# Six joint output parts kept by ScalarE in dead memory and added by VectorE behind the last steps

**Trace summary.** How to read it: one execution, slowest core, us unless ns; L and a number is a source line. 1 busy time by engine, 2 the same in 40 slices (tenths; PEclk the granted TensorE clock), 3 DMA queues, 4 the chain that set the end, 5 groups by cost and what they waited for, 6 DMA issues and landing times. The chain is left out here.

```text
span 449.4 us, 8800 instructions; the slowest of 8 cores (446.0 to 449.4 us)
## 1 busy us (share of the span) xinstructions
PE 417.6 (93%) x3012; PEld 313.8 (70%) x3012; DVE 360.9 (80%) x494; ACT 265.4 (59%) x455; POOL 243.4 (54%) x228
## 2 busy tenths in 40 slices
PE   0399999999999999998998999999999999999996
PEld 0278777677767667776876877767777766776684
DVE  2686879799999679999555677979999967999943
ACT  1458877566657668556212787766665766745620
POOL 1104668566636668865225466856663665766510
PEclk9999999999999999999999999999999999999999
DMA  7400399997999899999600039998899987988874
GB/s 200 129 1 2 78 232 214 222 209 179 203 206 227 176 223 215 216 238 223 134 0 0 1 90 230 222 201 209 177 214 198 225 182 174 208 197 201 201 181 134
DMA packets 26780, 76.09 MB, mean 169 GB/s; under 512 B 4720, under 2 KB 5744, under 8 KB 26736
## 3 DMA queue, kind: packets, MB, share of 16 engines
q1 hardware_dynamic: 22992, 68.72, 67.4%
q10 hardware_dynamic: 3744, 6.82, 6.8%
HBM read 10.51 MB, written 2.10 MB: 28 GB/s over the span
## 5 line engine op out<-in xcount | busy, mean ns | idle before, releaser
L894 POOL TENSOR_SCALAR probs<-probs,row_inv 128x1024 f32<-128x1024 f32 x120 | 134.9, 1126 | 123.1 <-POOLq L893 59.9
L676 DVE TENSOR_REDUCE neg_max<-ps_scores 128x1 f32<-128x1024 f32 x128 | 153.4, 1200 | 42.1 <-DVEq L675 42.0
L541 ACT ACTIVATE probs<-ps_scores,neg_max 128x1024 f32<-128x1024 f32 x120 | 134.1, 1117 | 69.5 <-ACTq L537 69.3
L692 DVE STREAM_TRANSPOSE probs_blocks<-probs 128x1024 f32<-128x1024 f32 x120 | 147.2, 1227 | 3.7 <-POOL probs L894 3.7
L425 PE MATMUL ps_scores<-k_heads,q_heads 64*128 64x512 f32 x768 | 106.2, 408 | 3.7 <-ACT probs L541 2.1
L456 PE MATMUL ps_small<-probs_t,v_pixels 128*64 128x256 f32 x896 | 102.9, 382 | 2.5 <-issue 2.5
L425 PEld LDWEIGHTS ps_scores<-k_heads,q_heads 64*128 64x128 f32 x768 | 68.0, 184 | 33.9 <-issue 12.6
L456 PEld LDWEIGHTS ps_small<-probs_t,v_pixels 128*64 128x64 f32 x896 | 63.4, 137 | 39.1 <-issue 12.1
L389 PE MATMUL ps_small<-xs,w_k 128*128 128x512 f32 x180 | 46.7, 410 | 3.9 <-DVE xs L784 3.9
L403 PEld LDWEIGHTS ps_small<-w_v,xs 128*128 128x128 f32 x384 | 46.8, 191 | 4.3 <-issue 4.3
L403 PE MATMUL ps_small<-w_v,xs 128*128 128x256 f32 x384 | 49.4, 286 | 0.0
(11 more groups left out here) (94 smaller groups left out, 379.7 us busy)
## 6 DMA issues: line engine op xcount, KB each, us to landing
probs_t<-probs_blocks SPq DMA_DIRECT2D x240, 256.0 KB, 6.0
w_stage<-w ACTq DMA_DIRECT2D x26, 256.0 KB, 6.2
acc<-x SPq DMA_DIRECT2D x8, 256.0 KB, 6.3
probs_t<-w SPq DMA_DIRECT2D x4, 256.0 KB, 9.1
y<-acc SPq DMA_DIRECT2D x2, 512.0 KB, 4.7
y<-acc SPq DMA_DIRECT2D x4, 256.0 KB, 2.9
w_stage<-w SPq DMA_DIRECT2D x2, 256.0 KB, 8.8
per_partition<-pm SPq DMA_DIRECT2D x1, 20.0 KB, 7.3
```

What stands on the lines that cost most here:

```text
L541: nc.scalar.activation(probs_of(layer, u), ps_s[n % SLOTS][:], ACT.Exp, bias=neg_max[:, u % 2:u % 2 + 1], accum_out=row_sum[:, u % 2:u % 2 ...
L676: nc.vector.tensor_reduce(neg_max[:, u % 2:u % 2 + 1], ps_s[(2 * layer * STEPS + u) % SLOTS][:], AX_X, ALU.max, negate=True).then_inc(max_ ...
L692: done = nc.vector.transpose(blocks[g % 3][:, :, :, u % 2, u // 2 % 2, :].rearrange("p (z t) c i -> p c z t i", t=2), probs_of(layer, u).r ...
L894: nc.gpsimd.tensor_scalar(probs_of(layer, u), probs_of(layer, u), row_inv[:, u % 8:u % 8 + 1], 1.0, ALU.mult, ALU.mult).then_inc(probs_rea ...
```

**Timings so far.**

| what | before |
|---|---|
| time, median of 3 runs | 450.66 us (450.56 to 453.16) |
| profiled execution, its own time | 451.15 us |
| span of its slowest core (all cores 446.0 to 449.4) | 449.4 us |
| TensorE busy | 417.6 us, 93% |
| VectorE busy | 360.9 us, 80% |
| ScalarE busy | 265.4 us, 59% |
| GpSimd busy | 243.4 us, 54% |
| additions onto `acc` (line 706), 44 of them | 29.6 us, 674 ns each |

**Reference program.**

```python
# layer 0, for each image
xn = group_norm(x, gn_w, gn_b)                       # 32 groups
q, k, v = split(qkv_w @ xn + qkv_b)                  # 8 heads of 64
a = softmax(q.T @ k / 8) @ v                         # over 1024 pixels
x = (x + proj_w @ a + proj_b) / sqrt(2)
# layer 1
q, k, v = split(x.T @ w_qkv + b_qkv)
x = x + (softmax(q @ k.T / 8) @ v) @ w_proj + b_proj
```

**Change tried.** The joint parts of pair 2 have been added onto `acc` by VectorE straight out of PSUM, in the step after their projection. For the first three of four quarters (two parts each, six in a layer) ScalarE now copies the part out of PSUM, the first one between the two exponentials of the step, the second behind them. The copies go to memory that holds nothing needed any more: `v` of pairs 1 and 2 (`v_pixels`) and the two buffers of `qk_sum`. VectorE adds the six copies onto `acc` after the last reciprocal of the layer, each with a wait for its own completion. The fourth quarter is handled as before.

```diff
--- before.py
+++ after.py
@@ -86,6 +86,13 @@
 
 WEIGHTS = [("k", 1, 0), ("q", 1, 1), ("v", 2, 2), ("v", 3, 3), ("o", 0, 5), ("k", 2, 6), ("q", 2, 8), ("o", 1, 11),
            ("k", 3, 13), ("o", 2, 18), ("q", 3, 19), ("v", 4, 20), ("v", 5, 22), ("k", 4, 24), ("q", 4, 25), ("o", 3, 27)]
+
+
+KEPT = 3
+
+
+def is_kept(key):
+    return key[0] == "proj" and key[1] == HELD + 1 and key[2] < KEPT
 
 
 def group_banks():
@@ -185,6 +192,7 @@
         o_out = sem("o_out")
         held_out = sem("held_out")
         held_split = sem("held_split")
+        part_out = sem("part_out")
         o_split = sem("o_split")
         qk_out = sem("qk_out")
         first_qk_out = sem("first_qk_out")
@@ -272,6 +280,12 @@
 
             return xs[:, part, quarter, 0:256]
 
+        def kept_part(quarter, part):
+
+            if quarter == 1:
+                return qk_sum[:, part, :]
+            return vst[:, HELD if quarter == 0 else HELD + 1].rearrange("p c m -> p (c m)")[:, part * BANK:(part + 1) * BANK]
+
         def held_sum(quarter):
 
             return vst[:, 0].rearrange("p c m -> p (c m)")[:, quarter * 256:(quarter + 1) * 256]
@@ -476,7 +490,7 @@
                 for i in range(2):
                     for n, (pair, wl, o) in enumerate(terms):
                         last = nc.tensor.matmul(out[:, i * 256:(i + 1) * 256], wo_part(pair, wl)[:, 2 * part + i, :], o, start=n == 0, stop=n == len(terms) - 1)
-                last.then_inc(to_dve, 1)
+                last.then_inc(to_act if both and quarter < KEPT else to_dve, 1)
 
             def group_mean(key):
 
@@ -583,6 +597,14 @@
                 act.sem_inc(small_free[n], 1)
                 act.sem_inc(o_out, 1)
 
+            def keep_part(layer, key):
+
+                _, _, quarter, part = key
+                act.wait_ge(to_act, 1).then_inc(to_act, -1)
+                own(nc.scalar.activation(kept_part(quarter, part), ps_m[bank[layer, key]][:], ACT.Copy))
+                act.sem_inc(small_free[bank[layer, key]], 1)
+                act.sem_inc(part_out, 1)
+
             def round_held():
 
                 nc.scalar.activation(xs[:, HI, :, 0:256], vst[:, 0].rearrange("p (q c) m -> p q (c m)", q=4), ACT.Copy).then_inc(held_out, 1)
@@ -601,6 +623,8 @@
                     keep_o(layer, key)
                 elif key[0] == "turn":
                     keep_turned(layer, key[1])
+                elif is_kept(key):
+                    keep_part(layer, key)
 
             def settle(layer, half, c):
 
@@ -635,7 +659,7 @@
             for layer in range(LAYERS):
                 before = BETWEEN
                 for step in range(STEPS):
-                    inputs = [key for key in before if key[0] in "qkv"]
+                    inputs = [key for key in before if key[0] in "qkv" or is_kept(key)]
                     exps(layer, 2 * step)
                     for key in inputs[:1]:
                         take(layer, key)
@@ -715,6 +739,12 @@
                     if layer + 1 == LAYERS and quarter == 1:
                         dve.sem_inc(out_ready, 1)
 
+            def add_kept(layer, quarter, part):
+
+                dve.wait_ge(part_out, 2 * KEPT * layer + 2 * quarter + part + 1)
+                at = acc[:, 2 * part:2 * part + 2, quarter_cols(quarter)]
+                own(nc.vector.tensor_tensor(at, kept_part(quarter, part).rearrange("p (c q) -> p c q", c=2), at, ALU.add))
+
             def keep_turned(layer, u):
 
                 dve.wait_ge(to_dve, 1).then_inc(to_dve, -1)
@@ -847,7 +877,7 @@
             for layer in range(LAYERS):
                 before = []
                 for step in range(STEPS):
-                    projections = [key for key in before if key[0] == "proj"]
+                    projections = [key for key in before if key[0] == "proj" and not is_kept(key)]
                     maxima(layer, 2 * step)
                     if step:
                         inverse(layer, 2 * step - 1)
@@ -862,6 +892,9 @@
                         turn(layer, 2 * step - 1)
                     before = steps[layer][step]
                 inverse(layer, 2 * STEPS - 1)
+                for quarter in range(KEPT):
+                    for part in range(2):
+                        add_kept(layer, quarter, part)
                 for key in before + END_A:
                     take(layer, key)
                     if layer + 1 < LAYERS and key[:3] == ("proj", 3, 1):
```

**Effect.** Run time stayed within half a per cent, up by 0.34%.

The time is 453.4 us (median of 20 runs) against 451.9 us for the kernel before on the same chips, a ratio of 1.0034 with a 95% interval of 1.0022 to 1.0046: the change makes the kernel 1.5 us slower. Both kernels have some runs far above these, which the ratio leaves out.

The account below looks back on a forecast made before the run. VectorE was taken to set the pace in late steps, TensorE close behind, DMA engines also full in the first layer. From 450.7 us, minus 0.3 (first layer) plus 1.1 (second) gave 451.5 us, range 449.3 to 453.9 us.

Parts of the forecast that it names:

- one term of the sum: First layer's term: a gain of 0.3 us left, most of the 1.0 us being lost to full DMA engines.
- The steps: Late steps of each layer: six adds, 3.6 us, leave VectorE; TensorE can use little, so the gain is 1.0 us.
- The second layer's end: Adds of 5.3 us are 2.6 us too long for VectorE's idle time; TensorE loses 2.1 us, net 1.1 us worse.
- The first layer, the step that failed: Full DMA engines take most of the 1.0 us gain, the late adds just fit, 0.3 us gain is left.
- The first part: First layer: the next attention product waits for probabilities brought by full DMA engines, so most of the 1.0 us is lost.
- The second part: First layer's end: with VectorE arriving 1.0 us early, adds of 5.3 us just fit into 5.45 us.
- The rivals: Layer ends: GpSimd's work stretches the adds to double length, near 456 us; slower by over 1% had chance 0.09.
- The strongest case against the forecast: Adds doubled beside GpSimd, both layer ends stall by over 2 us more, near 456 us; slower by over 1%: 0.09.

**Why the outcome was near the forecast and one term of the sum was wrong.**

The kernel is slower mainly because VectorE's six late additions are on the path at the second layer's end, where they cost 2.9 us, while the lighter steps of that layer gain 1.8 us. The six additions take about 6 us behind the last reciprocal of the softmax, and the copies of the probabilities that TensorE has transposed ("turned"), on which TensorE's last attention products wait, queue behind them. Without these additions, all else as in the change, the kernel took 0.9965 of the time before (450.4 us); with them 1.0034 (453.4 us). The first layer, where full DMA engines leave no gain in the steps, adds the rest. Places at a layer's end are given below from the attention product that TensorE runs just ahead of the turned blocks.

**The steps.** The forecast was that VectorE sets the pace in the late steps, that TensorE is close behind it and can use only about 1.0 us of the 3.6 us taken off VectorE in each layer. For the second layer the mechanism was right and the size too low: the steps became 1.8 us shorter, and from 395 to 425 us TensorE was busy for 30.0 of 30 us, where it had been for 28.5 (which is 1.5 us of idle time, not the 1.2 us counted on). Its waits for ScalarE's exponentials, 1.4 us in that stretch before, are gone. ScalarE can start an exponential only behind VectorE's maximum, so these waits go back to VectorE.

**The second layer's end.** The forecast was that the adds are 2.6 us too long for VectorE's idle time and that TensorE loses 2.1 us. It lost 2.9 us: the last attention products start 13.0 us behind the product ahead of the turned blocks instead of 10.1 us. The six additions with their waits had been put at 5.3 us and took 6.25 us. The addition itself was put at 0.64 us; the four from parts kept in `v_pixels` have a mean of 0.86 us, because one of them takes twice as long beside GpSimd. The gain in the steps and the loss at the end were both put 0.8 us too low, and the two errors cancel by luck: a net loss of 1.1 us was forecast and 1.1 us came.

**The first layer, the step that failed.** The forecast was that full DMA engines eat most of the gain there, that the late additions just fit into VectorE's idle time, and that 0.3 us is left as a gain. The first part is right, and more is lost than forecast: TensorE's unexplained waits ahead of attention products grew from 0.9 to 2.6 us at the median of the cores, and with the transfers of turned probabilities cut to an eighth they were gone in both kernels. The change then differed from the kernel before by 2.2 us instead of 1.5 us, a difference that is within the noise of the times.

The second part contradicts the first: if the steps cannot run faster, the last reciprocal does not come 1.0 us earlier either (it came 0.5 us earlier), and the additions took 5.8 us instead of 5.3 us. But what followed from it is small. The last attention products start 1.0 us later at the median of the cores (0.5 us on the core where they come last), and only 0.4 us of that lies behind the product ahead of the turned blocks, where the additions can act. On the cores where this product waited longest for transfers, the additions did fit. Where it did not wait, on one core, they cost the full 2.9 us.

The other 0.7 us is a later start of that product, 212.5 us instead of 211.8 us. Its cause stays open. With one wait for all six additions, and with the change in the first layer only, it started at 212.6 us, without the additions at 211.3 us; cores differ by 2 to 4 us in each execution, so 0.7 us between two executions may be chance. A second thing is not separated: on one core of eight TensorE's granted clock fell to its lower level (0.50 from 212 to 215 us) behind a wait of 1.94 us, and this product took 5.31 us instead of 3.67 us. In the one traced execution of the kernel before, no core shows this there.

The change in the first layer alone took 1.0027 of the time before (1.0008 to 1.0046), 1.2 us more, and 0.6 us more on the median core. The term was -0.3 us; it should have been about +0.4 us by what the second layer's 1.1 us leaves of the 1.5 us measured, and more by that run.

**Where the 4.45 us misled.** The forecast took 4.45 us as VectorE's idle time ahead of its first copy of a turned block in the first layer. It was read from one core, the slowest, where the product ahead of the turned blocks waited longest (1.66 us, start at 213.05 us). On the earliest core it started at 210.0 us, and VectorE's idle time there was the same 2.72 us as in the second layer; over the eight cores it was 2.72 to 4.45 us. The kernel before, first layer, VectorE of core 1:

```profile
214.84 0.69 DVE L721 COPY probs_t<-ps_scores 128x512 f32<-128x512 f32 x1 [2.72 <-DVEq L720]
```

With the change, the late additions cost the full 2.9 us on core 3, whose product started without a wait, at 209.38 us, and nothing on core 4, whose product waited 2.39 us. So the idle time that counts is set anew on each core by its wait for transfers.

**The rivals.** GpSimd's work beside the additions does stretch them, but only where the two meet. The strongest case against the forecast had all of them doubled, for 456 us. The change, the additions onto `acc` from 425.3 to 427.7 us (duration in ns, shortest, median and longest):

```profile
L746 DVE TENSOR_TENSOR acc<-v_pixels,acc x2: 673/1024/1374, 425.5 to 426.3; 128x512 f32<-128x512 f32 x2
```

GpSimd beside them:

```profile
425.76 1.37 POOL L927 TENSOR_SCALAR probs_blocks<-probs_blocks,row_inv 128x1024 f32<-128x1024 f32 x1 [0.33 <-POOLq L926]
```

The first addition, begun at 425.48 us ahead of GpSimd's instruction, took 673 ns; the second, begun at 426.3 us in the middle of it, took 1,374 ns. The Trainium skill, page "SBUF — State Buffer", section "Who interferes with whom", says that a VectorE instruction with two SBUF inputs contends with a GpSimd instruction that reads SBUF, that the shared port pair is an exclusive lock, and that issue order decides who blocks. The trace agrees: the addition that came second doubled, and GpSimd's scaling of the last unit, which began beside the first addition, took 1.37 us instead of 1.12 us. One or two such meetings at a layer's end, not six, are why the time did not go to 456 us.

ScalarE's six copies were no cause of the loss: with them and without the additions the kernel was faster than before, and the second layer's steps were 2.2 us shorter. The single waits cost 0.9 us at the second layer's end: with one wait for all six, the last products started 12.07 us instead of 13.0 us behind the product ahead of the turned blocks, and the kernel took 1.0012 (0.9993 to 1.0030) of the time before.

**What to carry to other kernels.**

Work taken off the engine that sets the pace is worth only as much as the next one can use: count that engine's idle time and what DMA allows, 1.8 us of 3.6 us here. Work put into an idle stretch costs nothing only if it ends before what comes next on that engine is due; measure that stretch on all cores, since the slowest core showed 4.45 us where two others had 2.72 us. And when one term of a sum says that a stage cannot get faster, the others must not let its end come earlier.

**What the runs showed of the hardware that was not expected.**

The transfers of turned probabilities can fill the DMA engines alone: from 130 to 150 us of the kernel before (core 2) their queue took 99.8% of the 16 engines' time, at 219 GB/s. From 190 to 212 us it took 90.7% and the weights' queue 9.9%. In the second layer, from 395 to 425 us, the engines' share rose from between 0.85 and 0.90 on the eight cores before to between 0.96 and 0.98 after. On two cores of the change TensorE waited 0.15 and 0.39 us there, without a releaser in the profile, ahead of the product that had not waited on any core before. That the same limit is reached there is likely and not shown.

TensorE's granted clock can fall behind a wait of about 2 us: on core 7 of the change it was 0.50 from 212 to 215 us, behind 1.94 us of waiting. The wait alone does not decide it, since core 4 waited 2.39 us at the same place and kept the full clock.

An addition of two SBUF operands, 128x512, took 673 ns begun ahead of a GpSimd instruction, 692 ns with none beside it, and up to 1,374 ns begun in the middle of one. A wait of VectorE for its own instruction cost about 0.2 us an addition (0.9 us less for five waits less).
